# Normalised rows of a graph layer: from ScalarE to GpSimd, one operation per block

### What is the reference?

```python
def _layernorm(x, axis=-1, eps=1e-05):
    m = jnp.mean(x, axis=axis, keepdims=True)
    v = jnp.var(x, axis=axis, keepdims=True)
    return (x - m) / jnp.sqrt(v + eps)

def gnn(X, edge_index, W_root, W_neigh, b):      # X: 6250 x 256, 106250 edges
    row, col = edge_index
    deg = segment_sum(ones, row)
    denom = jnp.maximum(deg, 1.0)[:, None]
    neigh_mean = segment_sum(X[col], row) / denom
    H = relu(X @ W_root + neigh_mean @ W_neigh + b)
    gg = segment_sum(jnp.abs(H[row] - H[col]) ** 2, row) / denom
    return jnp.tanh(gg)

x = x + gnn(_layernorm(x), stack([src, dst]), ...)
x = x + moe_top2_of_8(_layernorm(x))             # experts 256 -> 256 -> 256
```

### Which lines change?

The normalisation `x * rstd + nmr` of each block moves from an `activation` of ACT to a `tensor_scalar` of POOL. POOL walks the blocks in order; block t still waits until block t-2 has been transposed, as `xn` has two halves. POOL's zeroing of a stored group is threaded into the same walk: group g is waited for and zeroed after the normalisation of block 7g+20, and what is left comes at the end. ACT keeps its two copies per block and its counts.

```diff
@@ block.gpsimd @@
-            for g in range(TGRP):
+            def normed(t):
+                if t >= 2:
+                    pool.wait_ge(tr_done, t - 1)
+                pool.sem_inc(pool_turn, 1)
+                pool.tensor_scalar(xn[:, t % 2, :], rows[:, t, 0:D], rstd[:, t:t + 1], nmr[:, t:t + 1],
+                                   ALU.mult, ALU.add).then_inc(xn_done, 1)
+
+            def zero_group(g):
                 pool.wait_ge(xw_stored[g], 16)
                 if g < TGRP - 1:
                     pool.memset(rows[:, g * TBLK:(g + 1) * TBLK, D:2 * D + 1], 0.0).then_inc(rows_zero, 1)
+
+            pool.wait_ge(rstd_ready, 1)
+            for t in range(BLOCKS):
+                normed(t)
+                g, past = divmod(t - 2 * TBLK, TBLK)
+                if g >= 0 and past == TBLK - 1:
+                    zero_group(g)
+            for g in range(TGRP - 2, TGRP):
+                zero_group(g)
             gather_pass(xw_dram, 0)
@@ block.scalar @@
-            act.wait_ge(rstd_ready, 1)
-
-
-            def normed(t, par, early=False):
-                if not early:
-                    act.wait_ge(tr_done, t - 1)
-                act.activation(xn[:, par, :], rows[:, ds(t, 1), 0:D].rearrange("p a d -> p (a d)"), ACT.Identity,
-                               bias=nmr[:, ds(t, 1)], scale=rstd[:, ds(t, 1)]).then_inc(xn_done, 1)
...
-            normed(0, 0, True)
-            normed(1, 1, True)
             copy_tr(0, 0, True)
-            normed(2, 0)
             copy_tr(1, 1, True)
             products(0, 0)
             def two_blocks(i):
-                normed(2 * i + 1, 1)
                 copy_tr(2 * i, 0)
                 products(2 * i - 1, 1)
-                normed(2 * i + 2, 0)
                 copy_tr(2 * i + 1, 1)
                 products(2 * i, 0)
```

### Where does the old version spend its time?

One profiled execution on the slowest core, in us unless ns is written; L12 is line 12 of the kernel. 1 busy time (PEld: TensorE's weight loads), 2 busy tenths in 40 slices (PEclk: granted clock), 3 DMA queues, 4 the chain that ended last, 5 costly groups with the idle time before them and its releaser, 6 DMA issues.

```text
span 2864.4 us, 44214 instructions
## 1 busy us (share of the span) xinstructions
PE 2128.3 (74%) x6238; PEld 1048.7 (37%) x6239; DVE 2160.5 (75%) x5759; ACT 722.5 (25%) x2068; POOL 1887.7 (66%) x1922
## 2 busy tenths in 40 slices
PE   0767777767777777749999999999999933578780
PEld 0533333333444444312222222222222223366660
DVE  7678887776777777688888888888888888854455
ACT  8811111000000000033333333333333345122220
POOL 0167777777777777757777777777777733067770
PEclk9977777778888889769999999999999955589995
DMA  3133333363333333353333333333333343123338
GB/s 111 64 105 102 102 102 102 105 165 105 105 104 105 105 104 105 104 161 104 104 104 104 104 104 104 104 104 104 105 105 104 105 133 107 36 80 100 101 100 285
DMA packets 159744, 312.10 MB, mean 109 GB/s; under 512 B 36870, under 2 KB 99273, under 8 KB 159689
## 3 DMA queue, kind: packets, MB, share of 16 engines
q0 software_dynamic: 90240, 246.54, 29.4%
q1 hardware_dynamic: 69449, 65.01, 7.0%
HBM read 271.58 MB, written 39.84 MB: 109 GB/s over the span
## 4 chain that ended last, share of the span: by engine, by line
POOL 32%; DMA 23%; issue 18%; PE 9%; DVE 6%; ACT 3%; ACTq 2%; DVEq 1%; POOLq 1%; SPq 0%
POOL ring L465 31%; DMA ring<-h_rows,stage 9%; DMA ring<-xw_rows,stage 9%; PE ps L1441 5%; DMA ring<-x_rows,stage 4%; PE ps L1558 2%; ACTq L639 2%; ACT stage L633 1%; DMA ring<-pick_rows 1%; PE ps L1547 1%; DVE ring L1144 1%; DVE rows L1356 1%; DVE big L1189 1%; ACT ring L652 0%; PE ps L1567 0%
## 5 line engine op out<-in xcount | busy, mean ns | idle before, releaser
L1441 PE MATMUL ps<-ring,onehot 128*128 x3712 | 1680.4, 568 | 400.5 <-ACTq L654 217.5
L987 DVE TENSOR_TENSOR rows<-rows,ps 128x257 f32 (+1 forms) x1856 | 1028.7, 554 | 452.4 <-PE ps L1441 428.0
L1441 PEld LDWEIGHTS ps<-ring,onehot 128*128 128x128 f32 x3712 | 675.2, 212 | 1393.1 <-issue 1361.7
L465 POOL DMA_INDIRECT ring<-xw_rows,stage x832 | 801.8, 964 | 263.4 <-issue 225.6
L465 POOL DMA_INDIRECT ring<-h_rows,stage x832 | 790.7, 950 | 258.6 <-issue 228.4
L974 DVE TENSOR_SCALAR onehot<-iota_row,erow,nblk 128x128 f32<-128x128 f32 x1888 | 689.9, 367 | 3.2 <-issue 2.0
L652 ACT ACTIVATE ring<-ring 128x256 f32<-128x256 f32 x832 | 346.3, 416 | 661.2 <-DMA ring<-h_rows,stage 661.1
L633 ACT COPY stage<-idx_i 128x8 int32 (+1 forms) x208 | 40.8, 197 | 925.2 <-DMA ring<-xw_rows,stage 520.3
L513 POOL DMA_INDIRECT ring<-x_rows,stage x108 | 108.7, 1007 | 100.5 <-ACT stage L769 76.7
L855 DVE TENSOR_TENSOR big<-big 128x256 f32<-128x256 f32 x448 | 169.7, 420 | 3.8
L531 POOL DMA_INDIRECT pick_rows<-ring,stage x108 | 107.9, 999 | 35.5 <-issue 31.4
(11 more groups left out here) (190 smaller groups left out, 1316.6 us busy)
## 6 DMA issues: line engine op xcount, KB each, us to landing
ring<-xw_rows,stage POOLq DMA_INDIRECT x832, 2.7
ring<-h_rows,stage POOLq DMA_INDIRECT x832, 2.7
ring<-pick_rows SPq DMA_DIRECT2D x14, 896.0 KB, 8.7
xw_rows<-rows SPq DMA_DIRECT2D x7, 896.0 KB, 4.1
h_rows<-rows SPq DMA_DIRECT2D x7, 896.0 KB, 4.2
x_rows<-ring SPq DMA_DIRECT2D x7, 896.0 KB, 4.1
rows<-in_x SPq DMA_DIRECT2D x6, 896.0 KB, 10.9
ring<-h_rows SPq DMA_DIRECT2D x6, 896.0 KB, 6.7
```

The lines of the kernel that those rows point to most:

```text
L465: pool.indirect_dma_start(ring[:, (slot + 1) % TURN, 0:D], None, table, bass.IndirectOffsetOnAxis(ap=stage[:, h, c:c + 1], axis=0))\
L987: v.tensor_tensor(row, row, bank[(GROUP * h + c) % ACC_BUFS][:, 0:width], ALU.add).then_inc(added, 1)
L1441: mm(bank[s % ACC_BUFS][:, 0:width], onehot[:, h, c, :], ring[:, ds(chunks[c] % TURN, 1), 0:width].rearrange("p a d -> p (a d)"), start=Tr ...
```

### How long did it take before?

| | |
|---|---|
| time, median of 3 | 2860.44 us (2860.2 to 2863.07) |
| the profiled execution | 2866.17 us, span 2864.4 us |
| busy, whole span | PE 2128.3, PEld 1048.7, DVE 2160.5, ACT 722.5, POOL 1887.7 us |
| chain that ended last, by engine | POOL 32%, DMA 23%, issue 18%, PE 9%, DVE 6%, ACT 3% |
| the chain's largest line | POOL ring L465 (the gather), 31% |
| first normalised block starts | 69.5 us |
| first gather starts | 160.19 us |

### What did the forecast say?

The prediction took the walk over 49 blocks, set by ACT, to bound the start; 12 + 2.5 - 1.5 = 13 us saved gave 2847.5 us, 8 times in 10 between 2841 and 2857 us.

### What happened to the run time?

Run time stayed within half a per cent, down by 0.26%.

The changed kernel takes 2853.96 us in the median (2850.46 to 2856.5), beside 2860.7 us for the kernel before (2858.7 to 2863.92) in the same comparison: a ratio of 0.9974, interval 0.9967 to 0.9982, or about 7.4 us (5.1 to 9.4); the two medians lie 6.7 us apart. The profiled execution took 2852.45 us, with a span of 2850.7 us. That span is 13.7 us under the one before, but only 7.1 us of it lie ahead of the first gather. What follows the first gather took 2704.2 us before and 2697.6 us after, and in the four kernels of the experiments, where that part is the same work, between 2697.5 and 2702.2 us.

What follows compares the result with a forecast made beforehand.

Steps and rivals of the forecast that it cites:

- What bounds the start: Before the first gather, DVE's sort waits for PE's walk over 49 blocks; time saved up to block 38 reaches the end.
- The gain in the blocks with counts: In 24 blocks ACT still has most work and gives back nearly all of 0.5 us per block, about 12 us.
- PE's 85.3 us of waiting for ScalarE: PE's transposes wait 85.3 us for ACT, read as the sign that ACT sets the walk over the blocks.
- The gain in the twelve blocks after them: In the 12 blocks after those with counts PE soon becomes the limit; perhaps 2.5 us saved.
- GpSimd's pace: GpSimd's normalisation with its semaphores takes an estimated 0.7 to 1.0 us per block, under the pace of the walk.
- The rival in which it needs about 2 us per block: GpSimd slow in the walk: block 38 some 7 us later, about 2868 us; slower by over 0.2% had chance 0.08.
- The memsets' price of 1.5 us: GpSimd's memsets of 1604 ns, two before block 38, cost about 1.5 us through the two-deep buffer.
- DVE's slowing: Where GpSimd's reads slow DVE's sort, DVE's slack of 22 us takes it.
- The sum: Saving over the start: 12 + 2.5 - 1.5 = 13 us.

Runs made afterwards that it cites:

- the four kernels of the experiments: Changed kernel with counts moved (2846.07 us) or half width on GpSimd (2852.13 us); kernel before with counts moved (2858.67 us) or unused GpSimd operations (2860.88 us).

### Why was the prediction right in direction and too high in its sum?

**What bounds the start: right.** The prediction said that DVE's sort waits for PE, and PE for the walk over the 49 blocks (normalise, transpose, multiply, block after block), so that time saved up to block 38, ahead of which PE transposes the sort's keys, reaches the end. In the changed kernel DVE took the first keys that PE had turned 8.4 us earlier (128.10 for 136.51 us), the first gather started 7.1 us earlier (153.10 for 160.19), and the kernel is about 7.4 us faster (ratio 0.9974, 0.9967 to 0.9982). With ScalarE's two counts of each loop body moved ahead of its last copy as well, the first gather came 15.9 us earlier and the kernel was about 15 us faster (ratio 0.9947, 0.9931 to 0.9964). What is saved ahead of the first gather is passed on in full, within these intervals.

**The gain in the blocks with counts: the step that failed.** The prediction took ScalarE as the engine with the most work there and had it give back nearly all of its 0.5 us per block, 12 us in 24 blocks. Measured, from DVE's reciprocal, with which the walk may begin, to PE's matmul of the count total, ahead of block 26, the walk went from 50.4 to 46.1 us: 4.3 us. The main cause of this outcome is that ScalarE was not only busy, it stood in a serial loop with PE. Each loop body has two blocks and two counts. Its last copy, the copy of the product of block 2i out of PSUM, needs matmuls that start only after the copy of the transpose of the same block, with which the body begins once the normalisation is gone, and the two counts came behind that product copy.

So a body can't be shorter than copy, matmuls, copy and counts one after the other: 1.22 us from the second transpose copy to the second product copy, and 2.05 us for the rest, together 3.27 us. Before, one of the two normalisations stood inside the time in which PE worked: from the transpose copy of block 2i to its product copy it is 1.74 us before and after. Taking their 1.0 us out let ScalarE arrive earlier at the same wait, and the gap ahead of the product copy grew from 0.73 to 1.22 us from start to start. Half of the removed time was left as a gain, 0.50 us per two blocks.

Eleven bodies after the first make 5.4 us of it. Against that, the start up to the first body's last copy took 1.1 us longer (8.4 in place of 7.3 us from the reciprocal): there two matmuls of 128x256 took 1.06 us in place of 0.60, until 73.3 us before and until 74.9 us in the changed kernel. It was as long (8.3 us) when GpSimd's 49 operations were added to the kernel before with results that nobody reads, so the new place of the normalisation isn't needed for it; why those matmuls sped up when they did stays open.

With the counts moved into the gap and nothing else changed, a body took 2.34 to 2.60 us but for one, the count total came 9.5 us earlier than in the changed kernel, and the time fell from 2853.96 to 2846.07 us (against 2860.7 and 2861.96 us for the kernel before, in turn). With the counts moved and the normalisation left on ScalarE, a body took 3.29 us, so there the order alone was worth what the change was.

The prediction had taken PE's 85.3 us of waiting for ScalarE as the sign that ScalarE sets the walk; 70.3 us of them are the one wait until the walk begins, and only 15.0 us lie in it.

**The gain in the twelve blocks after them: nearly right.** The prediction said 2.5 us, with PE as the new limit. From the count total to the first turned keys the walk went from 17.33 to 14.15 us, 3.2 us, and from 113.95 to 128.10 us PE was busy throughout, 14.15 of 14.15 us:

```profile
core 0: us, PE busy (x) PEld busy (x) DVE busy (x) ACT busy (x) POOL busy (x), PEclk, DMA share, GB/s
68.80:113.95 45.15, 33.97 (x159) 26.24 (x159) 43.40 (x98) 30.58 (x100) 27.76 (x31) 1.00 0.18 62
113.95:128.10 14.15, 14.15 (x80) 12.10 (x81) 3.98 (x17) 8.90 (x26) 8.37 (x13) 1.00 0.34 122
```

Those are the stretches of the changed kernel. In the first, with the counts, no engine of the walk is full: PE 34.0, ACT 30.6, POOL 27.8 of 45.2 us, and ScalarE no longer has the most work. (DVE's 43.4 us are the sort.) No engine's sum explains the pace there; a loop of waits does.

**GpSimd's pace: right.** The prediction said 0.7 to 1.0 us per block, under that of the walk. Its operation took 0.554 to 1.07 us, 0.865 in the median beside the sort and 0.557 in the median between 116 and 128 us, where DVE did little. With half the width on GpSimd two blocks still took 3.27 us, and with the counts moved GpSimd kept up with 2.34 to 2.60 us for two, but for one body of 2.98 us behind its first memset. The rival in which it needs about 2 us per block did not come. (Its price of 7 us was low: 38 blocks at 2 us are 76 us, 9 us more than the 67.0 us from the first normalised block to the first turned keys before.)

**The memsets' price of 1.5 us: too high.** The prediction counted two memsets before block 38 and 1.5 us for them; there are three, behind blocks 20, 27 and 34. POOL's timeline in the changed kernel, around the first of them:

```profile
99.48 1.00 POOL L478 TENSOR_SCALAR hi_room<-rows,rstd,nmr 128x256 f32<-128x256 f32 x1 [1.56 <-PE ps L1378]
100.43 1.59 POOL L484 MEMSET rows<- 128x1799 f32 x1
102.01 2.87 POOL L478 TENSOR_SCALAR hi_room<-rows,rstd,nmr 128x256 f32<-128x256 f32 x3
106.02 0.70 POOL L478 TENSOR_SCALAR hi_room<-rows,rstd,nmr 128x256 f32<-128x256 f32 x1 [1.14 <-PE ps L1378]
```

From 99.48 to 106.02 us are 6.54 us, twice the 3.27 us of a body: the memset stood where POOL would have waited and cost the walk nothing. The body with the second (110.99 us) is 3.27 us too, and around the third (120.88 us) PE never paused. In the faster walk, with the counts moved, the first memset did hold PE up, by 0.6 us.

**DVE's slowing: taken for free, and only partly free.** The prediction said that where GpSimd's reads slow DVE's sort, its 22 us of waiting for PE absorb it. Ahead of block 38 they did: from the reciprocal to ready keys DVE took about 47 us in place of 42.5, and nobody waited for it. Behind block 38 DVE's operations between the transposes are the path, as the prediction said, but GpSimd still had blocks to normalise, and from the first to the third turned keys it took 15.66 us in place of 14.36. This 1.3 us is the difference between the 8.4 us at the first turned keys and the 7.1 us at the first gather. With GpSimd's operations added to the kernel before, and their results unused, that same stretch took 15.50 us and the first gather came 1.37 us later; with half the width of GpSimd's operations in the changed kernel it took 14.96 us. PE is not the reason. Its granted clock was 0.50 from 137 to 139 us of the changed kernel (1.2 of 2.4 GHz), after 2.87 us without work, and 1.00 before, but DVE waited 0.81 us for its second and its third turned keys in all six kernels. The second, in the kernel before and in the changed one:

```profile
144.09 0.42 DVE L875 COPY big<-ps 128x256 f32<-128x256 f32 x1 [0.81 <-PE ps L1402]
```

```profile
136.25 0.42 DVE L878 COPY big<-ps 128x256 f32<-128x256 f32 x1 [0.81 <-PE ps L1405]
```

**The sum.** Seen at the first gather: 0.9 us of an earlier reciprocal (scatter), 4.3 us in the blocks with counts, 3.2 us after them, less 1.3 us of slower DVE, 7.1 us in all; forecast was 12 + 2.5 - 1.5 = 13 us. The time forecast, 2847.5 us, was 6.5 us too low. That 2853.96 us still lies between the stated 2841 and 2857 us is owed to the width of the range, and in part to luck: the largest term was nearly three times too large, and smaller misses (0.7 us more in the twelve blocks, 1.5 us that the memsets did not cost, 0.9 us of scatter, against 1.3 us of slower DVE) made up for some of it. A term sized by an engine's work, where a wait was already showing in each body of the trace of before, is what missed.

### What carries over to other kernels?

Before an operation is taken off an engine, follow one loop body through all engines and ask whether the engine's next wait is for something that its own earlier operation started; if so, what is removed comes back in part as a longer wait, and independent work in the same program (here two counts) belongs into that gap. Read the cost of a wait from start to start of the operations around it, as overlapping operations hide part of it (0.35 us shown as idle, 0.48 us lost). Try that reordering first: here it alone brought as much in those bodies as taking the operation off the engine. An engine with slack ahead of one point can be the path behind it, so contention has to be priced in each stage by itself.

### What did the runs show of the hardware?

GpSimd and DVE hold each other up. DVE's `tensor_tensor` on two SBUF operands, 128x256 in f32, took 0.413 to 0.452 us with GpSimd quiet and up to 0.665 us with it at work in the changed kernel (0.696 with the counts moved); in the mean from start to start it went from 0.396 to 0.447 us. GpSimd's `tensor_scalar` took 0.557 us in the median with DVE nearly quiet and 0.865 us beside the sort. DVE's stream transposes took 0.71 us either way. The Trainium skill, page "SBUF — State Buffer", section "Who interferes with whom", has it that a DVE instruction with two SBUF inputs contends with a GpSimd instruction that reads SBUF. By that rule the sort is slowed and the transposes, with one input, are not, and the traces agree. The same page, section "SBUF: two separate sides", says that whichever of the two starts first has the shared port pair for its whole instruction, and that the other fully blocks. No DVE operation here was held for as long as that: the longest of all kernels was 0.696 us, 0.24 us above the longest with GpSimd quiet, and from start to start it was at most 0.65 us in the changed kernel (0.46 before), while GpSimd's operation lasts 0.55 us at least. Here the measurement decides, and the price was some 0.05 us per DVE operation in the mean.

GpSimd's `tensor_scalar` with two scalars read per partition took 0.557 us for 256 elements and 0.452 us for 128, both with DVE nearly quiet, so 0.82 ns per element and some 0.35 us fixed; its two-input operation took 3.988 us for 1792 elements, 2.2 ns per element with the fixed part in it. The bound that the prediction took from the two-input form (0.6 us) came out close only since the fixed part is large at this size. The Trainium skill, page "GPSIMD Engine Reference", section 4.1 "Engine selection", says that on GpSimd an operation with two inputs is about twice as slow as on VectorE and one with one input is roughly at line rate. The 0.82 ns per element for one input beside 2.2 ns for two go the same way; no run here has the same operation on both engines.
